# Holding the QKV weights of the windowed attention in SBUF for a whole layer, loaded in the phase before

### What is the reference?

```python
h = shift_token(x)
q, k, v = jnp.split(h @ wqkv, 3, axis=-1)      # x: (.., 2048, 1024), wqkv: (1024, 1536)
q = l2norm(q) * qs; k = l2norm(k) * ksc
q, k = rotary_xpos(q, k)
x = x + local_attention(q, k, v) @ wo          # window 512
h = layernorm(shift_token(x)) * lg + lb
a, g = jnp.split(h @ w1 + b1, 2, axis=-1)
x = x + (a * gelu(g)) @ w2 + b2                # both twice (l = 0, 1)
```

### What does the change do?

The two-slot buffer of chunks gives way to one that holds a layer's whole QKV matrix, 128 x 8 x 1536 in bf16 (24 KB per partition). It is filled by one transfer per layer on GpSimd's queue: for layer 0 at the start of H2, for layer 1 at the start of F_0_1, ahead of that phase's own loads of w1. The matmuls read column ranges of it.

```diff
-def phase_h2(prog, b, stack):
+def phase_h2(prog, b, stack, pre=None):
...
         ph = Phase(prog, "H2")
+        if pre:
+            pre(ph)
         l_sv = ph.dma("sync", rearr(b.xsave), b.x[:, :, 1:NT + 1])
...
-        wkv = sb("wkv", [128, 2, DC, 128], BF16)
...
-        l_wo = ph.dma("gpsimd", wosb[:], b.wo[l, :, :].rearrange("(c p) f -> p c f", p=128))
-        l_wkv = l_wo
...
+        l_wo = ph.dma("gpsimd", wosb[:], b.wo[l, :, :].rearrange("(c p) f -> p c f", p=128),
+                      waits=([("Lg", l_wkv_pre)] if l_wkv_pre is not None else []))
+        l_wkv = l_wkv_pre if l_wkv_pre is not None else l_wo
...
-                    l_wc = ph.dma("gpsimd", wkv[:, par, :, :],
-                                  b.wqkv[l, :, 128 * co:128 * co + 128].rearrange(
-                                      "(c p) f -> p c f", p=128), waits=qw2,
-                                  sem="Lw%d" % par)
-                    waits = [("V", vw), ("Lw%d" % par, l_wc)]
+                    waits = [("V", vw)]
+                    if co == 0 and qb == 0:
+                        waits.append(("Lg", l_wkv))
...
-                            pb[:, par, :], wkv[:, par, ci, :], sl,
+                            pb[:, par, :], wkv[:, ci, co * 128:co * 128 + 128], sl,
...
         for hf in range(2):
             ph = Phase(prog, "F%d_%d" % (l, hf))
+            if hf == 1 and pre:
+                pre(ph)
...
+        def mk_pre(l):
+            def pre(ph):
+                pf[l] = ph.dma("gpsimd", pf[("buf", l)][:],
+                               b.wqkv[l, :, :].rearrange("(c p) f -> p c f", p=128),
+                               waits=[("Lg", prog.cnt["Lg"])])
+            return pre
...
+            phase_h2(prog, b, stack, pre=mk_pre(0))
...
+            phase_inner_ffn(prog, b, stack, 0, pre=mk_pre(1))
```

More of the change, by code:

```diff
@@ L831, in phase_h2, with phase_inner_attn @@
         ph.run()
-def phase_inner_attn(prog, b, stack, l):
+def phase_inner_attn(prog, b, stack, l, wkv=None, l_wkv_pre=None):
     nc = prog.nc
@@ L861, in phase_inner_attn @@
             l_rc = ph.dma("sync", dst[:], src[:, :], sem="Lo")
-        l_wo = ph.dma("gpsimd", wosb[:], b.wo[l, :, :].rearrange("(c p) f -> p c f", p=128))
-        l_wkv = l_wo
+        if wkv is None:
+            wkv = astack.enter_context(nc.sbuf_tensor("wkvA" + str(l), [128, DC, 1536], BF16))
+            l_wo = ph.dma("gpsimd", wkv[:], b.wqkv[l, :, :].rearrange("(c p) f -> p c f", p=128),
+                          waits=[("Lg", prog.cnt["Lg"])])
+        l_wo = ph.dma("gpsimd", wosb[:], b.wo[l, :, :].rearrange("(c p) f -> p c f", p=128),
+                      waits=([("Lg", l_wkv_pre)] if l_wkv_pre is not None else []))
+        l_wkv = l_wkv_pre if l_wkv_pre is not None else l_wo
         v_ones = ph.op("vector", lambda e: e.memset(vTMl[:, :, :, 64:65], 1.0), inc="V")
@@ L878, in phase_inner_attn @@
         rb_state = {2: None, 3: None}
-        t_wkv_cons = {0: 0, 1: 0}
         for qb in range(NQB):
@@ L899, in emit_group @@
                     par = co % 2
-                    qw2 = []
-                    if t_wkv_cons[par]:
-                        qw2.append(("T", t_wkv_cons[par]))
-                    l_wc = ph.dma("gpsimd", wkv[:, par, :, :],
-                                  b.wqkv[l, :, 128 * co:128 * co + 128].rearrange(
-                                      "(c p) f -> p c f", p=128), waits=qw2,
-                                  sem="Lw%d" % par)
-                    waits = [("V", vw), ("Lw%d" % par, l_wc)]
+                    waits = [("V", vw)]
+                    if co == 0 and qb == 0:
+                        waits.append(("Lg", l_wkv))
                     if s_last[par] is not None:
@@ L912, in emit_group @@
                         sl = (b.cast[:, ci, 1:513] if ci < 4 else b.cast[:, ci, 0:512])
-                        tlast = ph.op("tensor", lambda e, ci=ci, par=par, sl=sl: e.matmul(
-                            pb[:, par, :], wkv[:, par, ci, :], sl,
+                        tlast = ph.op("tensor", lambda e, ci=ci, par=par, co=co, sl=sl: e.matmul(
+                            pb[:, par, :], wkv[:, ci, co * 128:co * 128 + 128], sl,
                             start=(ci == 0), stop=(ci == 7)),
                             waits=(waits if ci == 0 else []), inc="T" if ci == 7 else None)
-                    t_wkv_cons[par] = tlast
                     t_consume_cast = tlast
@@ L1160, in phase_inner_attn, with phase_inner_ffn @@
         ph.run()
-def phase_inner_ffn(prog, b, stack, l):
+def phase_inner_ffn(prog, b, stack, l, pre=None):
     nc = prog.nc
@@ L1348, in build @@
             return nc
-        phase_h2(prog, b, stack)
-        if stop == "h2":
+        pf = {}
+        def mk_pre(l):
+            def pre(ph):
+                pf[l] = ph.dma("gpsimd", pf[("buf", l)][:],
+                               b.wqkv[l, :, :].rearrange("(c p) f -> p c f", p=128),
+                               waits=[("Lg", prog.cnt["Lg"])])
+            return pre
+        with contextlib.ExitStack() as s_a0:
+            pf[("buf", 0)] = s_a0.enter_context(
+                nc.sbuf_tensor("wkvA0", [128, DC, 1536], BF16))
+            phase_h2(prog, b, stack, pre=mk_pre(0))
+            if stop == "h2":
+                tap_x(prog, b)
+                return nc
+            phase_inner_attn(prog, b, stack, 0, wkv=pf[("buf", 0)], l_wkv_pre=pf[0])
+        if stop == "attn0":
             tap_x(prog, b)
             return nc
-        for l in range(2):
-            phase_inner_attn(prog, b, stack, l)
-            if stop == "attn%d" % l:
+        with contextlib.ExitStack() as s_a1:
+            pf[("buf", 1)] = s_a1.enter_context(
+                nc.sbuf_tensor("wkvA1", [128, DC, 1536], BF16))
+            phase_inner_ffn(prog, b, stack, 0, pre=mk_pre(1))
+            if stop == "ffn0":
                 tap_x(prog, b)
                 return nc
[L1358 to L1361, removed]
+            phase_inner_attn(prog, b, stack, 1, wkv=pf[("buf", 1)], l_wkv_pre=pf[1])
+        if stop == "attn1":
+            tap_x(prog, b)
+            return nc
+        phase_inner_ffn(prog, b, stack, 1)
+        if stop == "ffn1":
+            tap_x(prog, b)
+            return nc
         phase_out(prog, b, stack)
```

### Where does the old version spend its time?

One profiled execution on the slowest core, in us unless ns is written; L12 is line 12 of the kernel. 1 busy time (PEld: TensorE's weight loads), 2 busy tenths in 40 slices (PEclk: granted clock), 3 DMA queues, 4 the chain that ended last, 5 costly groups with the idle time before them and its releaser, 6 DMA issues. The chain is left out here.

```text
span 5069.3 us, 40617 instructions; the slowest of 8 cores (5048.2 to 5069.3 us)
## 1 busy us (share of the span) xinstructions
PE 3259.6 (64%) x11024; PEld 1106.2 (22%) x11024; DVE 1730.2 (34%) x1847; ACT 1358.1 (27%) x1591; POOL 423.6 (8%) x426
## 2 busy tenths in 40 slices
PE   2655764765665762367575779696657757696981
PEld 0211211211111110112121234242112212242430
DVE  2121772863763854221211221311211121323215
ACT  2212542543543543122121320211122212211111
POOL 0000001000000000111102001011120110010100
PEclk8777777877876775665656589898666565797995
DMA  4002003003002002311202046365121120263653
GB/s 102 1 0 21 1 1 34 1 4 31 1 7 27 1 10 70 50 17 13 21 5 21 9 50 74 43 75 67 13 25 13 13 21 1 35 75 40 77 67 116
DMA packets 366384, 158.32 MB, mean 31 GB/s; under 512 B 261568, under 2 KB 351808, under 8 KB 364128
## 3 DMA queue, kind: packets, MB, share of 16 engines
q0 software_dynamic: 352784, 117.76, 21.5%
q1 hardware_dynamic: 13392, 37.97, 2.2%
HBM read 256.55 MB, written 16.78 MB: 54 GB/s over the span
## 5 line engine op out<-in xcount | busy, mean ns | idle before, releaser
L643 DVE TENSOR_TENSOR tmp<-psD,sqbuf 128x1024 f32<-128x1024 f32 x512 | 627.2, 1225 | 139.4 <-PE psD L633 84.5
L652 ACT ACTIVATE PTbuf<-tmp 128x1024 bf16<-128x1024 f32 x512 | 541.1, 1057 | 387.8 <-DVE tmp L643 357.0
L633 PE MATMUL psD<-qTO,kT 64*128 64x512 bf16 x1024 | 352.8, 478 | 192.7 <-DVE tmp L643 107.3
L1084 ACT ACTIVATE PTA<-psA,s_cf 128x1024 bf16<-128x1024 f32 x224 | 249.7, 1115 | 529.2 <-PE psA L1072 499.3
L668 PE MATMUL psD<-PTbuf,vTM 128*65 128x512 bf16 x1024 | 349.6, 443 | 64.9 <-ACT PTbuf L652 48.8
L1232 PE MATMUL psF<-xhat,w1b 128*128 128x512 bf16 x1408 | 338.8, 384 | 67.8 <-DVE xhat L1206 59.9
L1238 PE MATMUL psF<-xhat,w1b 128*128 128x512 bf16 x1408 | 332.7, 379 | 0.0
L1273 PE MATMUL psF<-Gbuf,w2b 128*128 128x512 bf16 x1408 | 308.3, 380 | 14.8 <-DMA w2b<-w2p 8.5
L1248 DVE SCALAR_TENSOR_TENSOR Gbuf<-psF,s_b1i,gel 128x512 bf16<-128x512 f32 x176 | 132.2, 751 | 502.5 <-ACT gel L1245 502.5
L1058 PE MATMUL psA<-qv,kb 64*128 64x512 bf16 x448 | 250.6, 559 | 14.9 <-DVE kb L974 12.0
L1245 ACT ACTIVATE gel<-psF,s_b1i 128x512 bf16<-128x512 f32 x176 | 120.9, 687 | 482.8 <-PE psF L1238 482.7
(11 more groups left out here) (200 smaller groups left out, 3288.6 us busy)
## 6 DMA issues: line engine op xcount, KB each, us to landing
w1b<-w1i POOLq DMA_DIRECT2D x88, 512.0 KB, 6.0
wkv<-wqkv POOLq DMA_DIRECT2D x96, 256.0 KB, 4.5
w2b<-w2p POOLq DMA_DIRECT2D x32, 704.0 KB, 8.4
x_res<-xT SPq DMA_DIRECT2D x1, 8192.0 KB, 29.9
wQ<-wqT POOLq DMA_DIRECT2D x32, 256.0 KB, 4.5
wP<-projT POOLq DMA_DIRECT2D x32, 256.0 KB, 4.5
xsave<-x_res SPq DMA_DIRECT2D x1, 8192.0 KB, 24.4
xo<-xsave SPq DMA_DIRECT2D x4, 2048.0 KB, 12.7
```

The lines of the kernel that those rows point to most:

```text
L633: tsm[par_h] = ph.op("tensor", lambda e, kc=kc, r0=64 * par_h, bank=bank, c=c: e.matmul(pb[:, bank, :], kT[r0:r0 + 64, c, kc * 128:kc * 12 ...
L643: v_addg[(kg, par_h, c)] = ph.op("vector", lambda e, par_h=par_h, bslot=bslot: e.tensor_tensor(tmp2[:, par_h * 2:par_h * 2 + 2, :], pb[:, ...
L652: s_expg[(kg, par_h, c)] = ph.op("scalar", lambda e, par_h=par_h, ptbase=ptbase: e.activation(pt[:, ptbase:ptbase + 2, :], tmp2[:, par_h * ...
L1084: s_expg[(kg, par_h, c)] = ph.op("scalar", lambda e, par_h=par_h, ptbase=ptbase: e.activation(pt[:, ptbase:ptbase + 2, :], pb[:, par_h * 2 ...
```

### How fast was the old version?

| | |
|---|---|
| time, median of 2 runs | 5067.8 us (5063.14 to 5072.46) |
| profiled execution: its own time | 5070.9 us |
| its span, slowest core | 5069.3 us |
| TensorE matmul busy | 3259.6 us (64%) |
| VectorE busy | 1730.2 us (34%) |
| ScalarE busy | 1358.1 us (27%) |
| GpSimd busy | 423.6 us (8%) |
| mean granted clock, core 5 | 0.740 |
| loads of wkv | 96 of 256 KB, 4.5 us median to landing |

### What happened to the run time?

Change in run time: -0.88%.

The changed kernel ran in 5035.93 us (median of 21 runs, fastest 5017.91), the kernel before in 5080.48 us (median of 20, fastest 5063.14). The ratio of the two is 0.9912 with a 95% interval of 0.9885 to 0.9939: 0.9% faster, or 45 us of 5067.8 with an interval of 31 to 58. Some executions of every kernel run a whole die at a lower granted clock and take some per cent longer; the ratios leave them out, and since the profiled execution of the changed kernel is one (span 5199.2 us on its slowest core, the time lost in feed-forward stages), its whole span is not used here, only rows and stretches of the attention phases.

The account below looks back on a forecast made before the run. The prediction took V's projection in each block to be held by its late weights: 5067.8 less 30.8 for the waits and 3 for the layer starts gives 5034 us, 0.7% faster, 8 in 10 between 5012 and 5060.

Parts of the forecast that it names:

- The wait for V's weights: Before V's first chunk in each block, TensorE waits for weights issued behind GpSimd's rotary products: 30.8 us over 8 waits.
- Q and K chunks: Q and K projections: no weight wait after the first block, squares on ScalarE end the waits, so holding weights gains nothing.
- The start of a layer: First projection of a layer: last rotary table and cast end the wait; tables perhaps earlier, 1 to 2 us each, 3 in all.
- The prefetch: 3 MB load before the first w1 chunks: some 27 us, a w1 chunk 6 more, hidden with about 20 us to spare.
- The danger named: Attention stages: TensorE, with fewer pauses, is granted a lower clock, which could lose 50 us and end at 5085 us.
- the removed traffic alone: The 96 small loads and their issues on GpSimd disappear; apart from the eight V waits they lie off the path.

### Why was the prediction right?

The forecast was 5034 us, 0.7% faster; the kernel came out at 5035.93 us, by the ratio 0.9% faster (0.6 to 1.2%). That the two times agree to 2 us is partly luck: the forecast counted down from 5067.8 us, the median of two executions, while 5035.93 us stands against 5080.48 us, and by the ratio the changed kernel would be at 5023 us (5010 to 5037) on the forecast's scale. The main cause is the one that was forecast: in each of the eight blocks the weights of V's first chunk were requested from GpSimd's queue only after the queue's rotary products, and TensorE waited for them to land.

- **The wait for V's weights, forecast at 30.8 us.** It was there and it came off whole. The stretch from the first rotary matmul of Q to the first matmul of V fell from 186.5 to 154.3 us over both layers, 32.2 us. With the old two-slot buffer and all 96 loads kept, and only V's first loads issued ahead of the rotary products, the stretch was 154.5 us and the kernel 0.7% faster (ratio 0.9929, interval 0.9901 to 0.9958). With one load per block put back behind those products in the changed kernel, it was 185.9 us and the gain was gone (ratio 1.0055, interval 0.9994 to 1.0116). That is the cause shown from both sides.
- **Q and K chunks, forecast to gain nothing.** 281.8 us before, 287.3 and 279.3 us in two profiles after: no gain above the scatter between profiles. The forecast's reading that none of these chunks waited for its weights after the first block was off by one wait of 0.49 us on core 5.
- **The start of a layer, forecast at 3 us in all.** It gave 0.5 us (32.7 to 32.2 us). The forecast saw that the wait ends with the last rotary table and the cast; strictly the first chunk's weights ended it on core 5, landing at 2061.57, 0.22 us after the cast's end. It also allowed for the table landing sooner with 512 KB less in flight. It did not: VectorE waited 14.75 us for it before and 13.56 us after on core 5, but on core 3 it was 11.71 and 13.75 us. The term was too large, though small.
- **The prefetch, forecast to hide with some 20 us to spare.** It hid. The load of 3 MB landed in 19.2 us where 27 were estimated, the two w1 loads behind it within 22 us of their issue, and w1's first matmul came 51.88 us after w1's issue, its wait still ended by VectorE, some 29 us after the last of them. The half of the feed-forward phase that holds it took 291.5 us against 292.1 before. The Trainium skill, page "DMA: Bandwidth & Descriptors", section "Anatomy of one DMA — SWDGE (gpsimd) path", gives a fit of 2.0 us plus the bytes at 436e3 per us: by it an estimate of 9.2 us for the 3 MB as written, or 16.4 us for the float32 read. The trace agrees with neither: it has 19.2 us, nearer to the second, and for 256 KB 4.5 us where the fit gives 2.6 or 3.2.
- **The V projection itself, not in the forecast.** The stretch of V's four chunks fell from 183.2 to 177.4 and 175.6 us. It was 177.9 and 178.8 us in the two other kernels that hold the matrix and 182.0 us in the one that keeps the two slots. So some 5 us go with holding the matrix and not with the wait. The traces locate 3.4 us of them: from the transpose that ends a chunk to the next chunk's first matmul it took 9.15 us, summed over the 24 later chunks of V (means of the 8 cores), in both kernels with two slots, and 5.6 to 5.8 us in all four profiles of kernels that hold the matrix, some 0.14 us per chunk. The slot's weights had landed by then (on core 5 at 2130.2 for a matmul at 2134.03), so no late transfer explains it. What is left in the code at that place is the matmul's wait on the transfer's semaphore and the address of the weights; no run separates the two. The rest of the 5 us lies within the scatter between cores.
- **The danger named, a lower clock in the attention stages worth 50 us.** It did not come: in the stretch from 2045 to 2885 us, about layer 0's attention phase, core 1 was granted 0.63 of the full clock before and 0.62 and 0.60 in two profiles after, and the projection matmuls kept their medians of about 380 and 630 ns.

Added up over stretches of the two attention phases: 32.2 us for the wait, 0.5 for the starts and about 6 to 8 for V, 39 to 41 us of the 45 measured, inside its interval of 31 to 58 us. The forecast's 34 us lies in that interval too; by the stretches it was short by what V gave and long by 2.5 us at the starts. Of the removed traffic alone (88 of 96 loads, 81 us less work on GpSimd) no more than those few us can have come: the kernel that left out 88 loads but kept the wait had no measurable gain.

### What carries over to other kernels?

A queue that issues transfers and also computes delays every load that stands behind its work: look for a load's issue in the timeline right after that engine's last product, and move the issue up before buying memory to hold the data. Here issuing V's first two loads earlier gave 0.7%, and holding the matrix for 24 KB per partition, with a prefetch, 0.9%; the intervals of the two overlap, and the traces show only some 5 us between them. If a matrix is then held, load it a phase early: at the start of its own phase it cost 9.3 us per layer.

### What did the runs show of the hardware that was not expected?

A load of 3 MB with a cast landed in 19.2 us in a feed-forward half, with that half's first w1 loads behind it, in 23.5 us beside 2 MB of tables and a load of 1 MB, and in 46.1 us beside an 8 MB store, which itself went from 24.4 to 39.9 us. The same bytes in 256 KB pieces take 4.5 us each from issue to landing, twelve of them 54 us if none overlapped, an estimate; but the first two of a layer, issued beside the tables and the 1 MB load, took 16.4 and 16.9 us. And a matmul that begins a chunk started 0.14 us later where its weights came from one of two slots, though they had landed 4 us before. After the long wait was gone the first V matmuls were no faster: the group of eight took 3.62 us, 3.57 us before. TensorE was still paused for 3.85 us by GpSimd's last product just ahead of them; that this pause keeps the clock at the lower level fits the rows but was not tried.
